# LSTM recurrence in front of causal attention: gate half 0 finished first, and the transpose of the output gates moved behind the new cells of half 0

## What was changed

Three things are done. On TensorE, the product of the first half of h with gate half 1 is issued behind the product of the second half of h with gate half 0, so gate half 0 is complete after two groups in place of three; gate half 1 is still complete after four. On VectorE, the new cells of half 0 are issued ahead of the transpose of the output gates. On ScalarE, `tanh_oc(0)` waits for that transpose as well as for its cells.

```diff
@@ -470,9 +470,9 @@
                         h = [ring[:, n % 2, k, 0:st + 1, :].rearrange("p t b -> p (t b)") for k in range(KT)]
                         pe.wait_ge(h_done[0], t + st + 1)
                         group(0, st, h[0], Wh[:, 0], False, False)
-                        group(1, st, h[0], Wh[:, 0], False, False)
                         pe.wait_ge(h_done[1], t + st + 1)
                         group(0, st, h[1], Wh[:, 1], False, True).then_inc(g_ready[0], 1)
+                        group(1, st, h[0], Wh[:, 0], False, False)
                         group(1, st, h[1], Wh[:, 1], False, True).then_inc(g_ready[1], 1)
                         output_gates(st, h[0], Wh[:, 0], False, False)
                         output_gates(st, h[1], Wh[:, 1], False, True).then_inc(o_ready, 1)
@@ -750,6 +750,8 @@
 
                         def tanh_oc(b):
                             act.wait_ge(c_done[b], t + st + 1)
+                            if b == 0:
+                                act.wait_ge(o_done, t + st + 1)
                             oc = state[:, nxt, OUTS_AT:STATE].rearrange("p (i b r) -> p i b r", i=2, b=KT)
                             nc.scalar.activation(TOC[b][:, :, :], oc[:, :, b, BATCH * st:BATCH * (st + 1)], ACT.Tanh).then_inc(tc_done[b], 1)
 
@@ -917,9 +919,9 @@
                         for b in range(KT):
                             dve.wait_ge(g_ready[b], t + st + 1)
                             v.transpose(Tsb[b][:, :], gp[b][:, 0:IFG]).then_inc(ifg_done[b], 1)
+                        new_c(0)
                         dve.wait_ge(o_ready, t + st + 1)
                         v.transpose(state[:, nxt, OUTS_AT:CELL_AT], gp_o[:, 0:KT * LANES]).then_inc(o_done, 1)
-                        new_c(0)
                         new_c(1)
                         for b in range(KT):
                             dve.wait_ge(tc_done[b], t + st + 1)
```

## The computation

```python
x_proj = jnp.einsum('ntd,df->ntf', x, Wx) + b
def step(carry, xp_t):
    prev_h, prev_c = carry
    h_bar = xp_t + prev_h @ Wh                 # [2, 1024], float32
    i, f, o = sigmoid(h_bar[:, 0:H]), sigmoid(h_bar[:, H:2*H]), sigmoid(h_bar[:, 2*H:3*H])
    g = jnp.tanh(h_bar[:, 3*H:4*H])
    next_c = f * prev_c + i * g
    next_h = o * jnp.tanh(next_c)
    return (next_h, next_c), next_h
x = x + lstm(x)          # 1024 dependent steps
x = x + attention(x)     # 16 heads, causal
```

## Where the time went without the edit

| | |
|---|---|
| time, median of 3 runs | 2407.46 us (2405.67 to 2411.56) |
| profiled execution | 2402.43 us, span 2400.7 us |
| mean granted TensorE clock | 0.989 of full speed |
| busy: PE, VectorE, ScalarE | 87%, 69%, 42% of the span |
| chain that ended last, by engine | PE 61%, VectorE 29%, ScalarE 6%, issue 4% |
| chain, by line | gate matmuls L313 31%, transposes of i, f, g L919 11%, `tanh_oc` L754 6%, transpose of the output gates L921 5%, new h L927 5%, new cells L909 4%, output gate matmuls L322 4% |

### Profiler output for the unedited kernel

The page is one execution under the profiler, slowest core; times in us unless marked ns, Lnnn a source line. Parts: engine busy times, 40 slices in busy tenths (PEclk is TensorE's granted clock), DMA queues, the critical chain, the costliest instruction groups (busy, mean ns, idle before and its releaser), DMA issues.

```text
span 2400.7 us, 138967 instructions
## 1 busy us (share of the span) xinstructions
PE 2091.7 (87%) x59472; PEld 1641.0 (68%) x59472; DVE 1663.7 (69%) x14520; ACT 1020.1 (42%) x4931; POOL 2.0 (0%) x5
## 2 busy tenths in 40 slices
PE   6888888888888889888998888888888888898888
PEld 4555677767777777767777666666666766776666
DVE  5777566667777777777777777777777777776343
ACT  2333234444444444444444444444444444444223
POOL 0000000000000000000000000000000000000000
PEclk9999899999999999999999999999999999999899
DMA  4011000000000000000000000000000000000000
GB/s 167 30 48 39 29 4 13 4 13 6 6 13 4 13 8 13 4 13 8 4 13 4 13 8 13 4 13 4 8 13 4 13 8 4 4 4 8 1 1 6
DMA packets 10105, 35.03 MB, mean 15 GB/s; under 512 B 1414, under 2 KB 4358, under 8 KB 9099
## 3 DMA queue, kind: packets, MB, share of 16 engines
q1 hardware_dynamic: 9484, 26.13, 3.0%
HBM read 16.16 MB, written 9.96 MB: 11 GB/s over the span
## 4 chain that ended last, share of the span: by engine, by line
PE 61%; DVE 29%; ACT 6%; issue 4%; DMA 0%; SPq 0%; DVEq 0%
PE gates_ps L313 31%; DVE gates_t L919 11%; ACT tanh_oc L754 6%; DVE state L921 5%; DVE h_ring L927 5%; DVE products L909 4%; PE gates_o_ps L322 4%; PE misc_ps L515 3%; PE scores_ps L376 3%; PE scores_ps L363 3%; PE scores_ps L351 2%; PE misc_ps L516 2%; DVE mx L897 2%; PE misc_ps L531 1%; PE misc_ps L532 1%
## 5 line engine op out<-in xcount | busy, mean ns | idle before, releaser
L313 PE MATMUL gates_ps<-Wh,h_ring 128*2 128x96 f32 (+1 forms) x32768 | 878.8, 248 | 270.8 <-DVE h_ring L927 263.9
L313 PEld LDWEIGHTS gates_ps<-Wh,h_ring 128*2 128x2 f32 (+1 forms) x32768 | 647.7, 97 | 462.4 <-DVE h_ring L927 421.4
L746 ACT ACTIVATE state<-gates_t 128x6 f32<-128x6 f32 x2048 | 387.1, 213 | 1030.6 <-DVE gates_t L919 1030.1
L919 DVE STREAM_TRANSPOSE gates_t<-gates_ps 128x96 f32<-128x96 f32 x2048 | 459.2, 262 | 479.5 <-PE gates_ps L313 476.2
L754 ACT ACTIVATE tanh_oc<-state 128x4 f32<-128x4 f32 x2048 | 381.7, 205 | 161.6 <-DVE state L909 161.6
L909 DVE CUSTOM_DVE_ANT_1 products<-state 128x4 f32<-128x4 f32 x4096 | 423.9, 160 | 0.0
L322 PE MATMUL gates_o_ps<-Wh,h_ring 128*2 128x64 f32 (+3 forms) x16384 | 417.7, 220 | 0.0
L927 DVE SCALAR_TENSOR_TENSOR h_ring<-tanh_oc 128x2 f32<-128x2 f32 x2048 | 329.5, 161 | 113.4
L909 DVE DVE_READ_ACCUMULATOR2_ANT state<- 128x1 f32 x4096 | 339.4, 83 | 0.0
L322 PEld LDWEIGHTS gates_o_ps<-Wh,h_ring 128*2 128x2 f32 (+3 forms) x16384 | 320.8, 98 | 0.2
L921 DVE STREAM_TRANSPOSE state<-gates_o_ps 128x64 f32<-128x64 f32 x1024 | 252.9, 247 | 0.8
(11 more groups left out here) (134 smaller groups left out, 1533.8 us busy)
## 6 DMA issues: line engine op xcount, KB each, us to landing
gate_inputs<-PT SPq DMA_DIRECT2D x15, 512.0 KB, 3.5
xp_st<-gate_inputs SPq DMA_DIRECT2D x15, 512.0 KB, 3.9
out<-out_rows SPq DMA_DIRECT2D x16, 128.0 KB, 1.8
xT<-x_t SPq DMA_DIRECT2D x1, 1664.0 KB
kv_all<-wx SPq DMA_DIRECT2D x1, 1024.0 KB, 4.9
Wh<-wh SPq DMA_DIRECT2D x1, 1024.0 KB, 9.7
Wqk<-w_qk SPq DMA_DIRECT2D x1, 1024.0 KB
kv_all<-b_x SPq DMA_DIRECT2D x1, 512.0 KB, 7.0
```

The costliest lines, as they stand in the source:

```text
L313: last = mm(gp[b][LANES * j:LANES * j + BATCH * (st + 1), 0:IFG], lhsT, rhs[:, at:at + IFG], start=start, stop=stop, skip_group_check=True ...
L746: nc.scalar.activation(gates[:, b, :, 0:O_AT].rearrange("p r g -> p g r"), Tsb[b][:, :].rearrange("p (g r) -> p g r", g=O_AT)[:, :, BATCH ...
L919: v.transpose(Tsb[b][:, :], gp[b][:, 0:IFG]).then_inc(ifg_done[b], 1)
```

## Forecast, written ahead of the run

The recurrence was taken as latency-bound, about 2.05 us for each of 1024 steps. The chain's +0.02 us a step, plus up to 0.04 where TensorE waits for h, gave about 20 us more: 2425 us, range 2393 to 2458.

## Timing with the edit

Slower: a run takes 3.0% more time than it did.

The changed kernel takes 2481.47 us (median, 2473.23 to 2484.67) against 2407.57 us for the kernel before, a ratio of 1.030 with a 95% interval of 1.027 to 1.033. It is slower by 74 us, or 0.072 us for each of the 1024 steps. The granted clock of the profiled execution is 0.984, against 0.989 before; the four gate groups of a step take the same time in both traces (0.86 us in the median step, from the first matmul's start to the last one's end), so the clock is not what makes the step longer.

A forecast was written before the change was run, and what follows sets the result against it.

The forecast's parts named there:

- The prediction's sum: Per step: +0.02 us from the chain, plus up to 0.04 us where TensorE had to wait for h; about 20 us.
- strongest counter-case: Second transpose could start some 0.05 us sooner; with more overlap, 0.02 us a step saved, 2387 us; chance of faster 0.22.
- the gain ahead is used up behind: Half 0's transpose and cells come 0.17 us sooner, but the output gates' transpose behind those cells starts 0.17 us later.
- free of the second transpose: VectorE has finished the second transpose by the time the cells of half 0 start, at about 603.82 instead of 604.00.
- from a transpose to its tanh: On ScalarE, a tanh follows the end of a transpose by 0.06 us, putting tanh_oc(0) at 604.30 against 604.28.
- the wait for the second half of h: On TensorE this wait now stands behind one gate group of 0.17 us; a stall between 0 and 0.04 us was expected.

## Looking back

### Why the prediction was wrong, and where it was right

**The direction was right, the size was not.** Slower was forecast, 2425 us with a range up to 2458; the kernel took 2481.47 us, 74 us more than before, where about 20 us were expected.

**Main cause: the second wait of `tanh_oc(0)`.** The change adds a wait on the transpose of the output gates beside the one on the cells. On ScalarE it became an instruction of its own, ahead of the tanh, and the signal that comes last passed through it. With one wait the tanh starts 0.02 us after the chain's last piece on VectorE; through the separate instruction (0.02 until it starts, 0.02 of itself, 0.04 to the tanh) it starts 0.08 us after. That is 0.06 us in every step, about 61 us in 1024 steps. The traces agree over all steps: from the first gate matmul to `tanh_oc(0)` the median is 1.67 us in the changed kernel, and 1.61 in the kernel before and in the one with both reorderings and one wait. Four runs show it. With both reorderings kept and one wait in place of two, the kernel took 2412.94 us against 2402.46 us for the kernel before. With both waits kept and only written in the other order, so that the early signal of the cells takes the separate instruction, it took 2416.20 us against 2402.94 us for the kernel before. In the kernel before, without any reordering, the second wait cost nothing when it held the early signal (2403.31 us against 2402.46) and 64 us when the late one passed through it (2466.50 us against 2402.94). By the ratios, 2.3 to 2.4 of the change's 3.0% are this wait.

The Trainium skill, page "Perfetto Trace Analysis", section "Identifying Dependency Chains", says that "instructions waiting on multiple engines may have EventSemaphore instructions inserted prior to the instruction with additional wait conditions". Here both signals come from one engine, VectorE, and such an instruction is there all the same: the line of the second wait shows 1024 EVENT_SEMAPHORE instructions of 17 ns each, and the program has grown by 1024 instructions. The same page of the Trainium skill, section "Per-engine timelines", draws an instruction of ScalarE with its own wait as waiting in a queue in front of the engine, after it has been fetched and pushed there. That could be why a late signal costs less when the tanh itself waits for it, and why the 0.04 us behind the separate instruction are exposed. It is not shown here: the chain has these 0.04 us, but no trace tells what the sequencer does in them.

**The step that failed: a term was left out.** The prediction summed durations of transposes, cells and tanh, and gave the added wait of `tanh_oc(0)` no price of its own: only the later time of its signal counted. Such a wait cost 0.06 us a step. The prediction's sum was 0.02 us a step, and up to 0.04 more where TensorE stalls; a plain step takes 2.11 us in place of 2.05 or 2.06, and the whole run 0.072 us a step more. Its strongest counter-case lay on the faster side, and nothing in its sum could reach the slow side that was measured.

**Right: in most steps the gain ahead is used up behind.** The prediction had the first transpose 0.17 us sooner, the cells of half 0 about 0.17 sooner, and the transpose of the output gates putting 0.17 back on the path to `tanh_oc(0)`. In the trace after, the first transpose starts 0.58 us after the step's first matmul where it was 0.75, the cells at 1.14 where it was 1.32. With the second wait out of the way, a step without extra work of VectorE takes 2.05 to 2.06 us, as before: the reordering is neutral there. The timeline of the kernel with both reorderings and one wait shows the pitch of two such steps:

```profile
1383.04 0.85 PE L313 MATMUL gates_ps<-Wh,h_ring 128*4 128x96 f32 x32 [0.98 <-DVE h_ring L927]
1385.10 0.85 PE L313 MATMUL gates_ps<-Wh,h_ring 128*6 128x96 f32 x32 [0.56 <-DVE h_ring L927]
1387.15 0.85 PE L313 MATMUL gates_ps<-Wh,h_ring 128*8 128x96 f32 x32
```

One part of this was tighter than the prediction had it. It took VectorE to be free of the second transpose when the cells of half 0 come; the chain of the changed kernel passes from the four gate groups through that second transpose to the cells, so VectorE had no time to spare there.

**Mis-sized: from a transpose to its tanh.** The prediction took 0.06 us for this hop, from a row that groups two transposes and does not show where the first one ends. The chain of the kernel with both reorderings and one wait has 0.02 us there, the same as the kernel before has from the cells to the tanh. So the 0.02 us a step that the prediction added for the later transpose did not appear in the plain steps. That slower was forecast at all rested on this and on the stall below, and neither made the kernel slower: the right direction was in part luck.

**Half right: the wait for the second half of h.** A stall of 0 to 0.04 us was expected on TensorE. In the changed kernel it doesn't show: the four groups take 0.84 to 0.86 us as before, and the second h comes closer behind the first, as only the first is held up by the added wait. It isn't there with one wait in place of two either (0.85 us). With TensorE's new order alone it does show: the two h take 0.37 us from the start of the first to the end of the second in place of 0.33, the groups take 0.90, and the time is unchanged (2401.46 us against 2402.46).

**Not foreseen: what is left, 0.5 to 0.6%.** Without the wait's cost the new order is still 10 to 13 us slower. The traces place this in steps in which VectorE has other work in front of the first transpose, of the attention or of adding h to x. There both transposes start late and back to back, so gate half 0 is no longer early. In the kernel before, VectorE fills the time of the tanh with the transpose of the output gates. The timeline of the kernel before in such a step:

```profile
1358.46 0.44 DVE L919 STREAM_TRANSPOSE gates_t<-gates_ps 128x96 f32<-128x96 f32 x2
...
1358.82 0.23 DVE L921 STREAM_TRANSPOSE state<-gates_o_ps 128x64 f32<-128x64 f32 x1
1359.01 0.17 DVE L909 CUSTOM_DVE_ANT_1 products<-state 128x4 f32<-128x4 f32 x1
...
1359.30 0.37 ACT L754 ACTIVATE tanh_oc<-state 128x4 f32<-128x4 f32 x2 [0.16 <-DVE state L909]
```

And the same step in the kernel with the new order and one wait:

```profile
1364.65 0.44 DVE L919 STREAM_TRANSPOSE gates_t<-gates_ps 128x96 f32<-128x96 f32 x2
...
1365.21 0.17 DVE L909 CUSTOM_DVE_ANT_1 products<-state 128x4 f32<-128x4 f32 x1
...
1365.39 0.24 DVE L922 STREAM_TRANSPOSE state<-gates_o_ps 128x64 f32<-128x64 f32 x1
...
1365.66 0.35 ACT L754 ACTIVATE tanh_oc<-state 128x4 f32<-128x4 f32 x2 [0.32 <-DVE state L922]
```

From the first transpose to `tanh_oc(0)` it is 0.84 us before and 1.01 with the new order. Counted over the whole trace of the kernel with one wait, the two transposes stand back to back, behind other work of VectorE, in 101 of the 1024 steps. In these, `tanh_oc(0)` comes 0.16 us later on average than in the same step of the kernel before, counted from the step's first matmul: 16 us in all. In the other 923 steps such delays add up to -0.1 us. The two traced executions differ by 15.6 us (2418.04 against 2402.43), so these steps account for what is left, as far as traces can show it; no run isolated it.

### What to carry to other kernels

Price a wait as an instruction when it is the second one of its consumer and the last signal may pass through it: look for an instruction of the sequencer between two pieces of the chain. Where one engine produces both inputs in order, one wait on the later signal will often do. Otherwise try the waits in the other order, so that the early signal takes the separate instruction: here that alone was worth 2.3%. And before moving work behind a dependent step of its own engine, see what it filled: here it filled the time of a tanh. Moving it cost nothing only where the step ahead became earlier by as much, and it paid nowhere.

### What was not expected of the hardware

A separate wait instruction on ScalarE costs nothing when its signal is already there (ratio 1.0007, interval 0.9996 to 1.0018, with one in each of 1024 steps). It costs 0.06 us each, about 64 us in all (ratio 1.0258), when the chain's last signal goes through it, although it is busy for only 17 ns. In every program here with two waits, the separate instruction was the wait written second.
